# Attention and graph layer on eight cores: x block 0 in two transfers, weights asked for by ScalarE, products on zeros ahead of x, and one instruction for all shifts

## The chip, the cores and the metric

The kernel runs on all 8 cores of one Trainium2 chip. Each core works on its own batch element, and the cores don't talk to each other; all of them start by loading from memory at the same time. The time is that of the slowest core, in device microseconds.

TensorE multiplies matrices out of SBUF into PSUM, ScalarE and VectorE work on SBUF and PSUM, GpSimd on SBUF alone. SyncE (SP) computes nothing here and issues transfers. Each engine runs its own list of instructions in order and waits on semaphores for the others.

## What is computed

```python
def _L0_gnn_ref(x, adj_matrix, Wq, bq, Wk, bk, Wv, bv, Wo, bo, gamma, beta):
    q = (x @ Wq.T + bq).reshape(B, N, H, Dh).transpose(0, 2, 1, 3)
    ...
    scores = jnp.einsum('bhnd,bhjcd->bhnjc', q, kc) / jnp.sqrt(Dh)
    scores = jnp.clip(scores, -10.0, 10.0)
    scores = jnp.where(mask == 0, -10.0, scores)
    attn = jax.nn.softmax(scores, axis=-1)         # over each chunk of 256 keys
    ctx = jnp.einsum('bhnjc,bhjcd->bhnd', attn, vc)
    out = ctx @ Wo.T + bo + x
    return (out - mu) * rsqrt(var + EPS) * gamma + beta

def _L1_gnn_ref(x, W, a, adj):
    h = x @ W
    e = leaky_relu(s1[:, :, None] + s2[:, None, :]) + (1.0 - mask) * -1e9
    return softmax(e, axis=-1) @ h

x = _layernorm(x + _L0_gnn_ref(x, adj, ...))
x = _layernorm(x + _L1_gnn_ref(x, W, a, adj))
```

On each core x is 2048 x 256 in f32, with 4 heads of 64 columns; the adjacency is 2048 x 2048 in int32 and the weights are 256 x 256.

## The kernel before

The 2048 rows are four blocks of 512 (NB), a block is four tiles of 128 (NT), the 256 columns are two tiles of 128 (FT). Every f32 operand of a product is split into an f16 value and an f16 rest, and a product is made in three passes (value by value, rest by value, value by rest; `split_mm`).

The program has three stages. The projections make Q, K and V of all four blocks (TensorE's `xT`, `weight_T`, `qk`, `v`). `attend` runs the first layer over 128 tiles of keys, in each of which TensorE makes the scores, VectorE clips them (`clip`), ScalarE takes the exponential (`exps`), GpSimd makes the rest (`rest`) and TensorE sums (`pv`); its output projection, two normalisations and residuals are laid between these steps. `gat` is the second layer, with its own normalisation. The order on each engine is written out by hand.

At the start SP asks for x block 0, then for the Q and K weights, two biases, the other weights, x blocks 1 to 3 and four rows. GpSimd makes the identity matrices meanwhile (`const_made` counts nine steps), and then waits for x block 1 before it asks for the adjacency. TensorE waits for `const_made`, transposes x block 0 (`xT(0)`, eight transposes into the PSUM tile `C`, a part of `R`), then the two weights. ScalarE rounds the transposed x to `xTh` and the weights to `WTh`, VectorE makes the rests `xTl` and `WTl` (`xT_rest`, `weight_rest`), and `qk(0, 0)` makes Q of block 0 in twelve products of 512 columns. ScalarE and VectorE read that into `Q` (`qk_value`, `qk_rest`).

A normalisation takes the mean and variance of each row on VectorE (`stats`, `mean`), 1 / sqrt(variance + eps) on GpSimd (`rstd`, into `rs`), the shift -mean / sqrt on VectorE (`shifts`, into `nmr`), and on ScalarE the scaled and shifted row (`normalise`). `shifts` runs for kind 0 and kind 1 (the two normalisations of the first layer) three times each, for kind 2 (the second layer) four times, the last of these in the tail; `shifts_half` does one half of block 3 at a time.

Of the kernel before, what the change touches and what calls it, by code (L numbers as in the profile page):

```python
# [21 lines left out]
ALU = mybir.AluOpType  # L22
# [7 lines left out]
P = 128  # L30
# [4 lines left out]
def adj_resnorm_kernel(nc, x, adj, Wq, bq, Wk, bk, Wv, bv, Wo, bo, gamma, beta, W1, a1, out):  # L35
# [3 lines left out]
    FT = F // P  # L39
# [3 lines left out]
    NT = BLK // P  # L43
# [17 lines left out]
    LAG = 2  # L61
    SLOTS = 6

    GLAG = 2
# [6 lines left out]
    with ExitStack() as ctx:  # L71
# [3 lines left out]
        def sem(name):  # L75
            return ctx.enter_context(nc.semaphore(name))
# [19 lines left out]
        xres, x_slots = xin, (xin[:, :, :], x1t[:, :, :], xearly[:, 0, :, :], xearly[:, 1, :, :])  # L96
# [79 lines left out]
        w1_in, bias_in, row_in, const_made = sem("w1_in"), sem("bias_in"), sem("row_in"), sem("const_made")  # L176
        bv_in = sem("bv_in")
        wT_psum, wT_hi, wT_split = sem("wT_psum"), sem("wT_hi"), sem("wT_split")
        wa_made, w1_hi, w1_split, bias_made = sem("wa_made"), sem("w1_hi"), sem("w1_split"), sem("bias_made")
        adj_in = [sem(f"adj_in{n}") for n in range(NB - 1)] + [sem(f"adj_in3_{i}") for i in range(len(small_stages))]  # L180
        adj_T, lim_made = sem("adj_T"), sem("lim_made")
        x_in = [sem(f"x_in{n}") for n in range(NB)]
        xT_psum, xT_hi, xT_split = sem("xT_psum"), sem("xT_hi"), sem("xT_split")
        q_psum, k_psum, v_psum = sem("q_psum"), sem("k_psum"), sem("v_psum")
# [109 lines left out]
        def half(h):  # L294

            return slice(h * NT // 2, (h + 1) * NT // 2)
# [40 lines left out]
        def _(sp):  # L337
            x_v = x.rearrange("b (k t p) f -> (b k) p t f", t=NT, p=P)

            def load_x(n):  # L340

                sp.dma_start(x_slots[n], x_v[n]).then_inc(x_in[n], 16)

            def load_w(i):

                sp.dma_start(wnat[:, i, :, :], (Wq, Wk, Wv, Wo)[i].rearrange("(t p) f -> p t f", p=P)).then_inc(w_in[i], 16)
# [5 lines left out]

            load_x(0)
            load_w(0)
            load_w(1)
            for i, r in enumerate((bq, bk)):
# [49 lines left out]
        def _(pool):  # L406
            for s in from_ahead:
                pool.sem_inc(s, AHEAD)
            pool.memset(ident[:, :], 0.0).then_inc(const_made, 1)
            pool.memset(identb[:, :], 0.0).then_inc(const_made, 1)  # L410
# [192 lines left out]
        def _(act):  # L603
# [153 lines left out]


            act.wait_ge(const_made, 9)
            act.activation(lrz[:, 0:1], lift[:, :], ACT.Exp)  # L760
# [43 lines left out]
        def _(dve):  # L804
# [118 lines left out]
            def shifts_half(kind, g, h):  # L923

                dve.wait_ge(ln_rstd[kind], g + h + 1)
                for t in range(NT)[half(h)]:
                    last = dve.tensor_scalar(nmr[:, t:t + 1], mv[:, t, 0:1], rs[:, 1, t:t + 1], -1.0, ALU.mult, ALU.mult)
                last.then_inc(ln_shift[kind], 1)

            def shifts(kind, g):  # L930

                dve.wait_ge(ln_rstd[kind], g + 1)
                for t in range(NT):
                    last = dve.tensor_scalar(nmr[:, t:t + 1], mv[:, t, 0:1], rs[:, 1, t:t + 1], -1.0, ALU.mult, ALU.mult)
                last.then_inc(ln_shift[kind], 1)

# [318 lines left out]
        def _(pe):  # L1255
            pe.wait_ge(const_made, 9)

            def weight_T(i):
# [39 lines left out]
            def xT(n):  # L1298

                pe.wait_ge(x_in[n], 16)  # L1300
                if n > 0:
                    pe.wait_ge(xT_split, n)
                for ft in range(FT):
                    for t in range(NT):
                        last = pe.transpose(C[:, ft, t * P:(t + 1) * P], x_slots[n][:, t, ft * P:(ft + 1) * P], ident[:, :])
                last.then_inc(xT_psum, 1)
# [217 lines left out]
            def gat_h(n, tiles=range(NT)):  # L1524

                for t in tiles:
# [10 lines left out]
                    ).then_inc(h_psum, 1)  # L1537

            xT(0)
            weight_T(0)  # L1540
# [86 lines left out]
```

## Time and profile before

| | |
|---|---|
| three runs | 493.74, 493.68, 492.42 us; median 493.68 |
| the profiled execution | 491.72 us |
| its spans, cores 0 to 7 | 487.1, 489.7, 489.6, 489.3, 487.1, 489.5, 489.7, 489.9 us |
| busy on core 7 | TensorE 89%, VectorE 82%, GpSimd 71%, ScalarE 65% |
| instructions | 12324 |

A span runs from a core's first to its last instruction. The profiled execution's own time is 1.82 us longer than its longest span. The rows are of core 7 where no other core is named. Busy shares are averages over stages with different limits.

### The profile page before, as it was taken

The numbers are of one execution on the slowest core, as the hardware profiler recorded it, in microseconds if no ns is written. First come the engines' busy times: TensorE is split into PE (matmuls) and PEld (weight loads), VectorE is DVE, ScalarE is ACT, GpSimd is POOL, SyncE is SP. The second block draws the span as 40 slices with busy tenths as digits, with TensorE's granted clock in tenths as the row PEclk, the third lists the DMA queues.
The fourth block names the chain that finished last, engine by engine and source line by source line (L and its number), as shares of the span: only waits on it lengthen the run. The fifth ranks groups of instructions, "written<-read, shape, count | busy, mean of one in ns | idle before, by whom it ended". The sixth has DMA issues, their size and how long they took to land.

```text
span 489.9 us, 12324 instructions; the slowest of 8 cores (487.1 to 489.9 us)
## 1 busy us (share of the span) xinstructions
PE 437.5 (89%) x5211; PEld 317.8 (65%) x5211; DVE 401.1 (82%) x712; ACT 317.5 (65%) x405; POOL 350.2 (71%) x299
## 2 busy tenths in 40 slices
PE   4998999999999989999899999888549999999992
PEld 3564766777776757776667767576317776676781
DVE  2546799999989898999999999979888799784734
ACT  2345867868548868659677557455346867969770
POOL 1342869888898899898897898879734465564661
PEclk9999999999999999999999999999667999999998
DMA  6999501560001034112211010000100000100102
GB/s 170 171 133 138 79 2 22 111 88 1 3 2 44 3 44 88 23 27 42 26 21 44 1 46 1 1 28 17 44 0 1 2 1 1 44 1 0 45 1 86
DMA packets 17238, 19.66 MB, mean 40 GB/s; under 512 B 1312, under 2 KB 15648, under 8 KB 17184
## 3 DMA queue, kind: packets, MB, share of 16 engines
q0 software_dynamic: 7488, 8.39, 12.4%
q1 hardware_dynamic: 9696, 10.49, 7.8%
q8 instruction: 41, 0.67, 0.6%
q14 instruction: 13, 0.11, 0.1%
HBM read 23.07 MB, written 2.10 MB: 51 GB/s over the span
## 4 chain that ended last, share of the span: by engine, by line
PE 48%; DVE 27%; ACT 9%; POOL 8%; issue 5%; DMA 1%; POOLq 0%; ACTq 0%; DVEq 0%
PE R L1372 9%; PE S L1341 9%; DVE probs L871 9%; PE S L1295 5%; POOL prest L477 5%; PE R L1295 4%; DVE R L1055 3%; PE S L1491 3%; PE S L1490 3%; PE S L1492 3%; PE R L1368 3%; ACT probs L642 3%; DVE st L907 2%; PE R L1369 2%; PE R L1469 2%
## 5 line engine op out<-in xcount | busy, mean ns | idle before, releaser
L477 POOL TENSOR_TENSOR prest<-probs 128x1024 f16<-128x1024 f32 x96 | 182.7, 1917 | 40.4 <-ACT probs L642 40.0
L642 ACT ACTIVATE probs<-probs,lift 128x1024 f32<-128x1024 f32 x128 | 145.5, 1148 | 80.6 <-DVE probs L871 80.2
L871 DVE SCALAR_TENSOR_TENSOR probs<-S,limit 128x1024 f32<-128x1024 f32 x128 | 151.2, 1213 | 2.1 <-PE S L1341 1.8
L1341 PE MATMUL S<-Q,K 64*128 64x512 f16 x768 | 96.4, 378 | 10.0 <-DVE probs L871 8.8
L1368 PE MATMUL R<-V,probs 128*128 128x65 f16 x768 | 100.7, 194 | 4.1 <-DVE osb L898 1.6
L1368 PEld LDWEIGHTS R<-V,probs 128*128 128x128 bf16 x768 | 83.6, 113 | 29.9 <-issue 18.2
L1369 PE MATMUL R<-V,probs 128*128 128x64 f16 x768 | 100.6, 194 | 0.0
L1370 PE MATMUL R<-V,prest 128*128 128x65 f16 x768 | 99.4, 192 | 0.0
L1372 PE MATMUL R<-V,probs 128*128 128x65 f32 x512 | 89.7, 288 | 0.0
L1372 PEld LDWEIGHTS R<-V,probs 128*128 128x128 f32 x512 | 76.7, 190 | 0.0
L248 POOL TENSOR_TENSOR prest<-probs 128x1024 f16<-128x1024 f32 x24 | 45.4, 1893 | 39.0 <-ACT probs L750 39.0
L1370 PEld LDWEIGHTS R<-V,prest 128*128 128x128 f16 x768 | 72.4, 99 | 0.0
L1369 PEld LDWEIGHTS R<-V,probs 128*128 128x128 bf16 x768 | 72.0, 98 | 0.0
L1492 PE MATMUL S<-V,prest 128*128 128x257 f16 x256 | 70.5, 275 | 0.0
L1341 PEld LDWEIGHTS S<-Q,K 64*128 64x128 f16 x768 | 30.8, 94 | 51.6 <-DVE probs L871 17.3
L1490 PE MATMUL S<-V,probs 128*128 128x257 f16 x192 | 53.3, 278 | 1.2 <-DVE r L1114 1.2
L1491 PE MATMUL S<-V,probs 128*128 128x256 f16 x192 | 53.8, 280 | 0.0
L711 ACT ACTIVATE R<-K,s 128x512 f32<-128x512 f32 x64 | 42.9, 678 | 11.3 <-DVE probs L1152 11.2
L1055 DVE SCALAR_TENSOR_TENSOR R<-limit,s,R 128x512 f32<-128x512 bf16 x56 | 41.9, 749 | 2.7 <-ACT s L661 2.2
L1152 DVE SCALAR_TENSOR_TENSOR probs<-limit,R 128x512 f32<-128x512 bf16 x48 | 32.6, 681 | 13.1 <-PE R L1469 12.5
L750 ACT ACTIVATE probs<-probs,g_lift 128x1024 f32<-128x1024 f32 x24 | 27.5, 1147 | 12.9 <-DVE probs L1152 12.9
L471 POOL TENSOR_TENSOR ctxs<-ctxs,osb 128x512 f32<-128x512 f32 x24 | 31.0, 1292 | 2.5 <-DVE osb L903 2.5
(173 smaller groups left out, 768.1 us busy)
## 6 DMA issues: line engine op xcount, KB each, us to landing
limit<-adj POOLq DMA_DIRECT2D x12, 512.0 KB, 12.8
xin<-x SPq DMA_DIRECT2D x5, 512.0 KB, 4.0
Q<-x1t SPq DMA_DIRECT2D x4, 512.0 KB, 2.9
out<-x1t SPq DMA_DIRECT2D x3, 512.0 KB, 3.2
probs<-x SPq DMA_DIRECT2D x2, 512.0 KB, 10.1
Q<-adj POOLq DMA_DIRECT2D x4, 256.0 KB, 4.2
x1t<-x SPq DMA_DIRECT2D x1, 512.0 KB, 8.9
WTh<-adj POOLq DMA_DIRECT2D x2, 256.0 KB, 4.1
```

The costliest lines, as they stand in the source:

```text
L477: pool.tensor_tensor(prest[:, t % SLOTS, :, :], probs[:, t % SLOTS, :, :], pbf[:, t % SLOTS, :, :], ALU.subtract).then_inc(pool_rest_made, 1)
L642: act.activation(probs[:, t % SLOTS, :, :], probs[:, t % SLOTS, :, :], ACT.Exp, scale=1.0 / SC, bias=lift[:, 0:1]).then_inc(exped, 1)
L871: dve.scalar_tensor_tensor(probs[:, t % SLOTS, :, :], S[:, t % 2, :, :], -CLIP, limit[:, tile(t), blk(n)].unsqueeze(1).to_broadcast([P, 2, ...
L1055: dve.scalar_tensor_tensor(r, limit[:, m, blk(n)], s12[:, m, 1:2], r, ALU.min, ALU.max).then_inc(run_step, 1)
L1341: last = pe.matmul(S[:, t % 2, e, :], lhsT=K[rows_e, kk, o, m * P:(m + 1) * P], rhs=Q[rows_e, n, qk * FT + o, :], start=(kk, qk) == passes ...
L1368: pe.matmul(o, lhsT=hi, rhs=Vp[:, m, 0, h, :], start=i == 0, stop=False)
L1369: pe.matmul(o[:, 0:DH], lhsT=hi, rhs=Vp[:, m, 1, h, 0:DH], start=False, stop=False)
L1370: last = pe.matmul(o, lhsT=rest, rhs=Vp[:, m, 0, h, :], start=False, stop=i == KT - 1)
L1372: last = pe.matmul(o, lhsT=probs[:, slot, e, cols], rhs=V[:, m, h * DV:(h + 1) * DV], start=i == 0, stop=i == KT - 1)
L1490: pe.matmul(acc[:, 0:F + 1], lhsT=hi, rhs=Vg[:, m, 0, 0:F + 1], start=first, stop=False)
L1491: pe.matmul(acc[:, 1:F + 1], lhsT=hi, rhs=Vg[:, m, 1, 1:F + 1], start=False, stop=False)
L1492: last = pe.matmul(acc[:, 0:F + 1], lhsT=lo, rhs=Vg[:, m, 0, 0:F + 1], start=False, stop=end)
```

## The change

Four edits, of which three concern the first microseconds.

- x block 0 comes in two transfers, two tiles of 128 rows each, with a semaphore each (`x0_in`). `xT(0)` goes tile by tile (both column tiles of a row tile, then the next) and waits for the second transfer only ahead of tile 2.
- The Q and K weights are asked for by ScalarE, as its first two instructions, and no longer by SP.
- TensorE runs eight products of 128x128 by 128x512 zeros (`warm_up`) ahead of everything; they write a part of `R` that is written anew before it is read. GpSimd makes the zeros as its first memset, in a part of `mdiag` that is not used until the second layer. The wait for `const_made` stands behind these products now.
- `shifts` and `shifts_half` do all their columns in one scalar_tensor_tensor, where there was one tensor_scalar for each tile.

```diff
+    WARM = 8
...
-            load_x(0)
-            load_w(0)
-            load_w(1)
+            for h in range(2):
+                sp.dma_start(x_slots[0][:, half(h), :], x_v[0, :, half(h)]).then_inc(x0_in[h], 16)
...
+            pool.memset(mdiag[:, 0, :, :], 0.0).then_inc(zeros_made, 1)
             pool.memset(ident[:, :], 0.0).then_inc(const_made, 1)
...
+            for i in range(2):
+                act.dma_start(wnat[:, i, :, :], (Wq, Wk)[i].rearrange("(t p) f -> p t f", p=P)).then_inc(w_in[i], 16)
             act.wait_ge(const_made, 9)
...
             def shifts(kind, g):
 
                 dve.wait_ge(ln_rstd[kind], g + 1)
-                for t in range(NT):
-                    last = dve.tensor_scalar(nmr[:, t:t + 1], mv[:, t, 0:1], rs[:, 1, t:t + 1], -1.0, ALU.mult, ALU.mult)
-                last.then_inc(ln_shift[kind], 1)
+                dve.scalar_tensor_tensor(nmr[:, :], mv[:, :, 0], -1.0, rs[:, 1, :],
+                                         ALU.mult, ALU.mult).then_inc(ln_shift[kind], 1)
...
-            pe.wait_ge(const_made, 9)
...
             def xT(n):
 
-                pe.wait_ge(x_in[n], 16)
                 if n > 0:
+                    pe.wait_ge(x_in[n], 16)
                     pe.wait_ge(xT_split, n)
-                for ft in range(FT):
-                    for t in range(NT):
-                        last = pe.transpose(C[:, ft, t * P:(t + 1) * P], x_slots[n][:, t, ft * P:(ft + 1) * P], ident[:, :])
+                for t, ft in ([(t, ft) for ft in range(FT) for t in range(NT)] if n > 0 else
+                              [(t, ft) for t in range(NT) for ft in range(FT)]):
+                    if n == 0 and ft == 0 and t % 2 == 0:
+                        pe.wait_ge(x0_in[t // 2], 16)
+                    last = pe.transpose(C[:, ft, t * P:(t + 1) * P], x_slots[n][:, t, ft * P:(ft + 1) * P], ident[:, :])
                 last.then_inc(xT_psum, 1)
...
+            def warm_up():
+
+                pe.wait_ge(zeros_made, 1)
+                zeros = mdiag[:, 0, :, :].rearrange("p t c -> p (t c)")
+                for i in range(WARM):
+                    pe.matmul(O[:, 0, :], lhsT=zeros[:, 0:P], rhs=zeros, start=True, stop=True)
+
+            warm_up()
+            pe.wait_ge(const_made, 9)
             xT(0)
```

SP's list of transfers began so before (`xin` is the place of x block 0, `Q` that of the untransposed weights, `bqk` of the biases):

```order
L342 DMA xin<-x 128x4x256
L346 DMA Q<-L_gnn_Wq 128x2x256
L346 DMA Q<-L_gnn_Wk 128x2x256
L357 DMA bqk<-L_gnn_bq 128x2x1
L357 DMA bqk<-L_gnn_bk 128x2x1
L346 DMA Q<-L_gnn_Wv 128x2x256
```

It begins so now:

```order
L357 DMA xin<-x 128x2x256 x2
L359 DMA bqk<-L_gnn_bq 128x2x1
L359 DMA bqk<-L_gnn_bk 128x2x1
L349 DMA Q<-L_gnn_Wv 128x2x256
L349 DMA Q<-L_gnn_Wo 128x2x256
```

and ScalarE's list begins with the two weights, ahead of its table load:

```order
L763 DMA Q<-L_gnn_Wq 128x2x256
L763 DMA Q<-L_gnn_Wk 128x2x256
L765 ACT_TABLE_LOAD
L765 ACTIVATE lrz<-lift 128x1
L639 ACTIVATE xTh<-R 128x2x512
```

One transfer became two on SP, and two left SP for ScalarE, so what follows on SP stands one place further up.

TensorE's list now begins with the eight products on zeros (`mdiag`), and then goes on as it did (x's transposes, those of the weights, Q's twelve products):

```order
L1547 MATMUL R<-mdiag 128x512 x8
L1308 MATMUL R<-ident,xin 128x128 x8
L1264 MATMUL S<-ident,Q 128x128 x8
L1296 MATMUL S<-xTh,WTh 128x512 x2
L1296 MATMUL S<-xTl,WTh 128x512 x2
```

In attention, VectorE stood so around the shifts of the first normalisation of block 0, between the scaling of one pair of sums (`osb`) and the clipping of the next two score tiles (`probs`):

```order
L879 RECIPROCAL rz<-R 128x8
L900 TENSOR_TENSOR R<-R,rz 128x2x4x64
L903 TENSOR_TENSOR osb<-R,osb 128x2x4x64
L934 TENSOR_SCALAR nmr<-mv,rs 128x1 x4
L871 SCALAR_TENSOR_TENSOR probs<-S,limit 128x1024 x2
```

It stands so now:

```order
L884 RECIPROCAL rz<-R 128x8
L905 TENSOR_TENSOR R<-R,rz 128x2x4x64
L908 TENSOR_TENSOR osb<-R,osb 128x2x4x64
L937 SCALAR_TENSOR_TENSOR nmr<-mv,rs 128x4
L876 SCALAR_TENSOR_TENSOR probs<-S,limit 128x1024 x2
```

Four instructions became one in the same place.

## Rows read from the trace of the kernel before

**Rows 1.** The list of cores.

```profile
core 0: 487.1 us, clock 0.971
core 1: 489.7 us, clock 0.971
core 2: 489.6 us, clock 0.971
...
core 7: 489.9 us, clock 0.971
```

**Rows 2.** Chain that ended last, core 2, 0 to 20 us: start, us, what.

```profile
0.73 6.82 DMA xin<-x
7.54 0.14 issue
7.68 1.96 PE R L1305 x8
...
9.66 1.03 ACT xTh L636
...
12.59 2.78 PE S L1295 x12
...
15.46 1.28 ACT Q L630 x2
```

**Rows 3.** Chain that ended last, core 1, 0 to 20 us.

```profile
0.73 6.61 DMA xin<-x
...
15.26 1.27 ACT Q L630 x2
```

**Rows 4.** Chain that ended last, core 7, 0 to 60 us.

```profile
0.73 4.33 DMA xin<-x
...
10.11 4.93 PE S L1295 x12
...
15.13 1.27 ACT Q L630 x2
```

**Rows 5.** Chain that ended last, core 0, 0 to 20 us.

```profile
12.51 1.27 ACT Q L630 x2
```

**Rows 6.** Timeline of core 2, 17 to 21 us: start, us, instructions, [idle before].

```profile
17.22 3.22 POOL L426 DMA_DIRECT2D limit<-adj  x4 [13.67 <-DMA x1t<-x]
...
20.23 1.04 PE L1305 MATMUL R<-ident,x1t 128*128 128x128 f32 x8
```

**Rows 7.** Core 2's timeline and transfers (KB, us to landing), then core 1's transfers.

```profile
1.22 0.50 SPq L346 DMA_DIRECT2D Q<-L_gnn_Wq  x1
1.76 0.46 SPq L346 DMA_DIRECT2D Q<-L_gnn_Wk  x1
...
Q<-L_gnn_Wq SPq DMA_DIRECT2D x1, 256.0 KB, 7.0
Q<-L_gnn_Wk SPq DMA_DIRECT2D x1, 256.0 KB, 7.1
...
Q<-L_gnn_Wq SPq DMA_DIRECT2D x1, 256.0 KB, 6.8
```

**Rows 8.** Timeline, 0 to 26 us, GpSimd's first memset of the program.

```profile
2.13 0.20 POOL L409 MEMSET ident<- 128x128 f32 x1 [1.70 <-issue]
```

**Rows 9.** Chain, pieces of the shifts; groups by form (count, busy, mean ns).

```profile
157.67 0.48 DVE nmr L934 x4
...
297.69 0.48 DVE nmr L934 x4
...
409.54 0.45 DVE nmr L934 x3
...
484.74 0.46 DVE nmr L934 x3
...
L1084 DVE SCALAR_TENSOR_TENSOR abq<-msm 128x4 f32<-128x4 f32 x4 | 0.7, 164 | 0.0
```

**Rows 10.** The page, busy time of each engine.

```profile
PE 437.5 (89%) x5211; PEld 317.8 (65%) x5211; DVE 401.1 (82%) x712; ACT 317.5 (65%) x405; POOL 350.2 (71%) x299
```

More of the change, by code:

```diff
@@ L177, in adj_resnorm_kernel @@
         bv_in = sem("bv_in")
+        zeros_made = sem("zeros_made")
         wT_psum, wT_hi, wT_split = sem("wT_psum"), sem("wT_hi"), sem("wT_split")
@@ L182, in adj_resnorm_kernel @@
         x_in = [sem(f"x_in{n}") for n in range(NB)]
+        x0_in = [sem(f"x0_in_half{h}") for h in range(2)]
         xT_psum, xT_hi, xT_split = sem("xT_psum"), sem("xT_hi"), sem("xT_split")
@@ L925, in shifts_half @@
                 dve.wait_ge(ln_rstd[kind], g + h + 1)
-                for t in range(NT)[half(h)]:
-                    last = dve.tensor_scalar(nmr[:, t:t + 1], mv[:, t, 0:1], rs[:, 1, t:t + 1], -1.0, ALU.mult, ALU.mult)
-                last.then_inc(ln_shift[kind], 1)
+                dve.scalar_tensor_tensor(nmr[:, half(h)], mv[:, half(h), 0], -1.0, rs[:, 1, half(h)],
+                                         ALU.mult, ALU.mult).then_inc(ln_shift[kind], 1)
             def shifts(kind, g):
                 dve.wait_ge(ln_rstd[kind], g + 1)
-                for t in range(NT):
-                    last = dve.tensor_scalar(nmr[:, t:t + 1], mv[:, t, 0:1], rs[:, 1, t:t + 1], -1.0, ALU.mult, ALU.mult)
-                last.then_inc(ln_shift[kind], 1)
+                dve.scalar_tensor_tensor(nmr[:, :], mv[:, :, 0], -1.0, rs[:, 1, :],
+                                         ALU.mult, ALU.mult).then_inc(ln_shift[kind], 1)
             def mix_rest(g, o):
```

## Prediction

> **What bounds the kernel now.** I read the list of cores first, because the time is that of the slowest one. Six of the eight end within 0.6 us of each other, the last at 489.9 us, and two end at 487.1 ([rows 1] has three of the six and one of the two). So a change counts only if it helps every one of the six, and I ask what sets the two apart.
>
> The chain of work that ended last answers it at its very beginning. On core 2 it starts with the transfer of x block 0, which lands at 7.54 us; then TensorE transposes the block (7.68), ScalarE rounds it (9.66), VectorE makes its rest and behind it that of the Q weights, TensorE makes Q of block 0 in twelve products (12.59, 2.78 us) and ScalarE reads Q at 15.46 [rows 2]. The reader should see that nothing else stands between x's landing and 15.46: every engine waits for the one before it. Core 1 is the same, with x landing at 7.34 and Q read at 15.26 [rows 3]. Core 7 is another case: its x lands at 5.06, but the same twelve products take 4.93 us, so Q is read at 15.13 [rows 4]. Core 0 reads Q at 12.51 [rows 5].
>
> Now subtract that moment from each core's span [rows 1]: 474.6 (core 0), 474.4 (core 1), 474.1 (core 2), 474.8 (core 7). It is nearly one number. What the first 15 us win or lose is therefore still there at the end, and the two early cores are early for this reason alone. The cores lose in two ways: x late (cores 1 and 2), or x in time and a slow first Q (core 7).
>
> The second way is TensorE's clock. 4.93 us for twelve products of 512 columns is 0.41 us each, 2.78 us is 0.23: the two levels, 1.2 and 2.4 GHz. The eight transposes show them too, 1.96 us on core 2 at 7.68 and 1.04 us for the next block at 20.23 [rows 2, 6]. Both cores did the same sixteen transposes and then waited; on core 2 the clock was up at the products, on core 7 it was not. The Trainium skill ("TensorE: Matmul & The Clock Gate", Part 1) says that the low level is the default, that sustained activity lifts it, and that the moment varies with where the first products fall; the two cores agree with it.
>
> The profiled execution took 491.72 us, 1.82 us more than its longest span. The three other runs have a median of 493.68, 1.96 us above it. If core 2 met core 7's clock, it would lose 4.93 - 2.78 = 2.15 us and end at 491.75 + 1.82 = 493.6: I read the slower runs as that coincidence, which no row proves.
>
> **x in two transfers, weights from ScalarE.** In the kernel before, SP asked for x first and for the Q and K weights at 1.22 and 1.76 us; on core 2 they landed 7.0 and 7.1 us later, at 8.22 and 8.86 [rows 7]. That is 512, 768 and 1024 KB of one queue. Now SP asks for two halves of 256 KB, and ScalarE for the weights at the same time. No row shows two queues at once. If they take turns, x's second half comes where the Q weights came before, as the third of four quarters: 8.22 us on core 2, and 1.22 + 6.8 = 8.02 on core 1 [rows 3, 7]. That is later than whole x came. If x's queue is served as if alone, it comes at x's old 7.54; if the weights go first, at 8.86. I take 8.22, since the two queues start together and the parts are of equal size.
>
> The Trainium skill ("DMA: Bandwidth & Descriptors", "Issuing engines are not separate DMA queues") says that requests of SP and ScalarE run on the same 16 engines and interleave, and that asking from several saves the sequencer's time only. By that rule x would not come sooner at all, which is my first rival; no row here can show it, since only SP asked before.
>
> What the halves do win is that four of the eight transposes are done when the second half lands. The remaining four take 0.52 us at the high clock (half of 1.04) or 0.98 at the low one (half of 1.96). From the end of the transposes to Q's reading core 2 took 15.46 - 9.64 = 5.82 us [rows 2]; it stays, since the weights' own branch (transposes, rounding) lies under ScalarE's and VectorE's work on x. With 0.14 us from landing to TensorE's start as before, core 2 reads Q at 8.22 + 0.14 + 0.52 + 5.82 = 14.70, or 15.16 with slow transposes, against 15.46; core 1 at 14.50 or 14.96 against 15.26. Their spans become 488.8 and 488.9, or 489.3 and 489.4.
>
> **Products on zeros.** They wait for GpSimd's first memset, which starts at 2.13 us, where the ident memset of 0.20 us stood [rows 8]. The zeros are four times as wide, so 0.2 to 0.8 us. Eight products at core 7's 0.41 take 3.3 us, so they end between 5.6 and 6.2. On core 2 that is before x's halves are in: they cost nothing. On core 7, where x landed at 5.06, they push the transposes back by up to 1 us; even if all eight then run at the low clock, it ends them near 8.0, reads Q near 13.8 with fast products, and ends at 13.8 + 474.8 = 488.6, no longer last. So core 7's way of losing is gone if TensorE is up at the first Q product, and I expect it: TensorE is busy from 2.5 us on, against 5.20 before, with the same wait before Q. Whether it is up as early as 8.4 us, for the four transposes on core 2, is open, since its products end at 6 and it idles until the halves come; I take the middle of the two.
>
> That makes the front worth 489.9 - 489.2 = 0.7 us. Bounds: x's second half at 7.54 gives 0.7 more, so 1.4; the weights first and slow transposes, 8.86 + 0.14 + 0.98 + 5.82 = 15.80 on core 2, give 489.9 again and so nothing.
>
> The other engines have room. ScalarE's two requests (0.5 us each, by SP's own [rows 7]) push its table load back by 1 us, and its first work on core 2 is at 9.66 [rows 2]. GpSimd's constants come later by the one memset and are asked for behind the zero products. x block 1 lands on core 2 at 17.22, is wanted at 20.23 before and near 19.5 now [rows 6], and SP asks for it one request earlier; were that room gone, each further us would be lost whole. The adjacency's load follows that landing and is not wanted before the projections of all four blocks are done.
>
> **One instruction for the shifts.** Four instructions of one column took 0.48 us on the chain [rows 9], 0.12 us each. One scalar_tensor_tensor of 128x4 has a row, 0.164 us [rows 9], no longer than one of these lasts; it takes the place of four, so three steps of 0.12, 0.36 us, go. On the chain of core 7 such a group stands five times in attention, from 157.67 to 297.69, once at 409.54 in the second layer, and once in the tail at 484.74 [rows 9], where nothing runs beside it. The two halves of block 3 save one step each, 0.12. TensorE is busy for 89% of the span [rows 10] and may take over at once; so I count half of the five (0.9), half of the one at 409 (0.2), half of the two halves (0.1), and the tail whole (0.4): 1.6 us. Bounds: the tail alone, 0.4, or all of them, 7 x 0.36 + 0.24 = 2.8.
>
> **Sum:** 491.72 - 0.7 - 1.6 = 489.4 us. Against the median of 493.68 that is 0.9% less, part of it because the clock's coincidence on a late core should no longer happen. Under 0.3%, 1.5 us, this measurement can hardly be told from no change.
>
> **Rivals.**
> A. The transfers win nothing: the weights go ahead of x, and TensorE takes over wherever VectorE is shortened. 491.72 - 0 - 0.4 = 491.3. For it: one set of transfer engines, and TensorE's busy share; against it: the five groups stand on the chain. Chance 0.14.
> B. The zero products don't do what they are for: on some late core the clock is low again when Q starts, because TensorE idled from 6 us to past 8. Then 2.15 us come on top: 491.6 with the shifts as forecast, 492.8 with the tail alone. For it: core 7 was low after 4.9 us of transposes and waiting; against: that core started from nothing. Chance 0.17.
> C. Slower: x's second half comes behind even the later weights on a late core, and its transposes and Q run at the low clock. With the forecast's shifts, 495.2 us (0.3% over the median) needs a span of 495.0 before the shifts, so Q read at 20.5 on core 1, so x in at 20.5 - 5.82 - 2.15 - 0.98 - 0.14 = 11.4 us. From there on the change loses, one for one. The K weights, the last of the megabyte, landed at 8.86, so this needs 2.5 us more than any row shows. Chance 0.04.
>
> **How the numbers follow.** The forecast has 0.62, A 0.14, B 0.17, C 0.04, and 0.03 is left below the bounds. The low end is both bounds at once, 491.72 - 1.4 - 2.8 = 487.5; the high end, 491.8, takes in A and the better part of B. The limit for "faster" is 492.2: the forecast, A and half of B lie under it, less something for a median that moves with x's landing: 0.82. B's rest and that something make 0.13; slower is C and a trifle, 0.05.
>
> **What would show it.** Right: x's second half lands on cores 1 and 2 near 8.1 us; the first twelve Q products take 2.8 us on all eight cores; Q is read before 15.2 on each; span less that moment falls to about 473; the shift is one instruction of about 0.2 us at each place, and the tail from the last statistics is 0.4 shorter. Wrong: a core with 4.9 us for those products, x's half past 9 us, or zero products that still run when both halves are in on the late cores. The sum fails most easily at the half that I counted of the shifts, which no row prices, and at x's landing beside a second queue.

## The result, and the profile after

The changed kernel took 504.04 us (median; 502.17 to 506.64) against 493.16 for the kernel before in the same comparison: ratio 1.0224, 95% interval 1.0183 to 1.0266. It is slower, and by more than the worst rival had. In some executions of several kernels here, the one before included, the cores of one die ran long at a lower clock; ratios and times below leave those out.

The list of cores of the profiled execution, as in [rows 1], and the page's busy times, as in [rows 10]:

```profile
core 0: 504.6 us, clock 0.949
core 1: 500.0 us, clock 0.959
core 2: 500.7 us, clock 0.959
...
core 7: 502.2 us, clock 0.952
...
PE 445.9 (88%) x5204; PEld 323.4 (64%) x5219; DVE 406.2 (80%) x680; ACT 318.2 (63%) x405; POOL 351.5 (70%) x300
```

No engine is the bound by share. TensorE's busy time is 8 us longer, of which the products on zeros are 3.4 (on core 6), and its mean granted clock fell from 0.971: work ran at a low clock somewhere. VectorE has 32 instructions fewer than before and is busy 5 us longer.

**The shifts.** The new instruction's group on core 6 (duration minimum, median, maximum in ns), and its neighbours in the timeline of that core, at 184, 421 and 500 us:

```profile
L937 DVE SCALAR_TENSOR_TENSOR nmr<-mv,rs x10: 151/1390/1860, 158.1 to 500.0; 128x4 f32<-128x4 f32 x10
...
184.09 1.05 POOL L446 TENSOR_TENSOR rs<-rs,mhalf 128x4 f32<-128x4 f32 x1
185.13 1.88 POOL L480 TENSOR_TENSOR prest<-probs 128x1024 f16<-128x1024 f32 x1
185.18 1.86 DVE L937 SCALAR_TENSOR_TENSOR nmr<-mv,rs 128x4 f32<-128x4 f32 x1 [0.56 <-POOL rs L446]
187.07 1.09 ACT L675 ACTIVATE x1t<-r,nmr,rs 128x256 f32<-128x256 f32 x2 [1.85 <-DVE nmr L937]
188.23 0.82 PE L1344 MATMUL S<-Q,K 64*128 64x512 f16 x6 [1.73 <-DVE probs L876]
...
421.46 1.89 POOL L251 TENSOR_TENSOR prest<-probs 128x1024 f16<-128x1024 f32 x1
421.52 1.85 DVE L937 SCALAR_TENSOR_TENSOR nmr<-mv,rs 128x4 f32<-128x4 f32 x1 [0.92 <-POOL rs L446]
...
500.04 0.16 DVE L937 SCALAR_TENSOR_TENSOR nmr<-mv,rs 128x4 f32<-128x4 f32 x1 [1.47 <-POOL rs L446]
```

Same instruction, same shape: 0.16 us in the tail, 1.86 at 185 us. At 185, GpSimd's power (L446) ends, and two things follow on its end: the shift on VectorE, which a semaphore releases, and GpSimd's own next instruction, a subtraction of 128x1024, which waits for nothing more. The subtraction is first by 0.05 us, and the shift ends when the subtraction ends. Five of the ten full shifts are held so (185, 261, 421, 453, 481 us), a sixth for 0.93 us (338). Kind 0's shifts and the one in the tail meet no such start and take 0.15. ScalarE then waits 1.85 us for the shift, the clipping queued behind it on VectorE is late, and TensorE idles 1.73 us for its scores' place.

In the kernel before the four one-column instructions stood beside the very same subtraction on core 7, and were not held:

```profile
184.65 1.89 POOL L477 TENSOR_TENSOR prest<-probs 128x1024 f16<-128x1024 f32 x1
184.70 0.58 DVE L934 TENSOR_SCALAR nmr<-mv,rs 128x1 f32<-128x1 f32 x4 [0.56 <-POOL rs L443]
186.46 0.82 PE L1341 MATMUL S<-Q,K 64*128 64x512 f16 x6 [0.45 <-DVE probs L871]
```

**The clock in attention.** Busy times of core 6 by stretches; the column behind POOL is the granted clock:

```profile
180.00:185.00 5.00, 5.00 (x97) 3.29 (x94) 4.51 (x7) 5.00 (x5) 4.88 (x5) 1.00 0.00 0
185.00:190.00 5.00, 2.96 (x55) 1.74 (x51) 4.79 (x5) 3.11 (x5) 4.92 (x6) 1.00 0.11 9
190.00:195.00 5.00, 5.00 (x41) 4.87 (x40) 2.40 (x3) 4.54 (x6) 2.74 (x2) 0.50 0.83 204
195.00:200.00 5.00, 5.00 (x29) 2.74 (x28) 3.83 (x6) 1.56 (x2) 3.55 (x3) 0.50 0.00 0
200.00:205.00 5.00, 5.00 (x73) 3.94 (x74) 2.92 (x5) 1.97 (x4) 2.40 (x2) 0.97 0.31 47
...
270.00:275.00 5.00, 5.00 (x31) 3.38 (x32) 2.13 (x4) 0.60 (x1) 3.44 (x3) 0.50 0.00 0
```

Behind the idle stretch, TensorE runs at the low level (0.50 of 2.4 is 1.2 GHz) for some ten microseconds, and so again behind the shift held at 261 us. Before, all such stretches of core 7 between 180 and 275 us have 1.00. Four cores (0, 4, 6, 7) have both falls, the others only the second. Falls as such are not new: between the two layers (from about 343 us) and in the tail (from about 483) the kernel before has them on all eight cores.

**The front.** Core 2's timeline, then its transfers, answering to [rows 2, 7]:

```profile
2.72 3.59 PE L1547 MATMUL R<-mdiag 128*128 128x512 bf16 x8 [2.72 <-POOL mdiag L411]
6.10 1.06 PE L1308 MATMUL R<-ident,xin 128*128 128x128 f32 x4
7.46 1.12 PE L1308 MATMUL R<-ident,xin 128*128 128x128 f32 x4 [0.30 <-DMA xin<-x]
...
11.55 0.60 PE L1296 MATMUL S<-xTh,WTh 128*128 128x512 f16 x2 [1.98 <-DVE WTl L813]
...
13.57 1.06 PE L1296 MATMUL S<-xTh,WTh 128*128 128x512 f16 x2
...
xin<-x SPq DMA_DIRECT2D x2, 256.0 KB, 5.7
...
Q<-L_gnn_Wq ACTq DMA_DIRECT2D x1, 256.0 KB, 5.6
Q<-L_gnn_Wk ACTq DMA_DIRECT2D x1, 256.0 KB, 6.6
```

x's second half landed at 7.42 us, the first Q product started at 11.55 (12.59 before), and the gain was lost in the products: TensorE had idled 1.98 us ahead of them, the first ones ran at the high rate (0.60 for a row of two), the next at the low one (1.06), and Q was read at 16.11, later than before. Six of the eight cores took 4.3 to 4.6 us from the first Q product to Q's reading, cores 4 and 7 took 2.86.

### The profile page after: what moved, and what is told of

It reads as the page before. It is cut to its first block, busy times and chain, and to the rows that moved or that the text cites. A ratio compares the mean times of both kernels' runs of the same rounds, so it can differ in the third digit from the quotient of the medians.

```text
span 504.8 us, 12295 instructions; the slowest of 8 cores (500.0 to 504.8 us)
## 1 busy us (share of the span) xinstructions
PE 445.9 (88%) x5204; PEld 323.4 (64%) x5219; DVE 406.2 (80%) x680; ACT 318.2 (63%) x405; POOL 351.5 (70%) x300
## 4 chain that ended last, share of the span: by engine, by line
PE 46%; DVE 26%; POOL 9%; ACT 9%; issue 7%; DMA 1%; POOLq 0%; ACTq 0%; SPq 0%; DVEq 0%
PE R L1375 10%; PE S L1344 9%; DVE probs L876 9%; PE S L1296 5%; POOL prest L480 5%; PE R L1296 4%; DVE R L1058 3%; PE R L1371 3%; PE S L1493 2%; DVE st L912 2%; PE S L1494 2%; DVE probs L1155 2%; PE S L1495 2%; PE R L1372 2%; PE R L1373 2%
## 5 line engine op out<-in xcount | busy, mean ns | idle before, releaser
L1344 PE MATMUL S<-Q,K 64*128 64x512 f16 x768 | 99.5, 388 | 12.6 <-DVE probs L876 11.3
L1371 PE MATMUL R<-V,probs 128*128 128x65 f16 x768 | 102.0, 196 | 4.0 <-DVE osb L903 1.6
L1371 PEld LDWEIGHTS R<-V,probs 128*128 128x128 bf16 x768 | 85.3, 115 | 31.0 <-issue 18.5
L1375 PE MATMUL R<-V,probs 128*128 128x65 f32 x512 | 95.0, 299 | 0.0
L1375 PEld LDWEIGHTS R<-V,probs 128*128 128x128 f32 x512 | 81.0, 200 | 0.0
L1372 PEld LDWEIGHTS R<-V,probs 128*128 128x128 bf16 x768 | 72.8, 99 | 0.0
```

The lines of the kernel that those rows point to most:

```text
L1344: last = pe.matmul(S[:, t % 2, e, :], lhsT=K[rows_e, kk, o, m * P:(m + 1) * P], rhs=Q[rows_e, n, qk * FT + o, :], start=(kk, qk) == passes ...
L1371: pe.matmul(o, lhsT=hi, rhs=Vp[:, m, 0, h, :], start=i == 0, stop=False)
L1372: pe.matmul(o[:, 0:DH], lhsT=hi, rhs=Vp[:, m, 1, h, 0:DH], start=False, stop=False)
L1375: last = pe.matmul(o, lhsT=probs[:, slot, e, cols], rhs=V[:, m, h * DV:(h + 1) * DV], start=i == 0, stop=i == KT - 1)
```

## Experiments

Two measures are used beside the ratio. The first is the moment at which ScalarE reads Q of block 0. The second is a core's span less that moment, which was 474.1 to 474.8 us on the eight cores before: it leaves the front out. E1, E4, E7, E8 change the front; the others start from the kernel before unless said otherwise.

**E1, the front alone.**

```diff
-                dve.scalar_tensor_tensor(nmr[:, :], mv[:, :, 0], -1.0, rs[:, 1, :],
-                                         ALU.mult, ALU.mult).then_inc(ln_shift[kind], 1)
+                for t in range(NT):
+                    last = dve.tensor_scalar(nmr[:, t:t + 1], mv[:, t, 0:1], rs[:, 1, t:t + 1], -1.0, ALU.mult, ALU.mult)
+                last.then_inc(ln_shift[kind], 1)
```

> The changed kernel with the old four one-column shift instructions: only the three edits of the first microseconds are left. Theory 1 (the loss comes from the single shift instruction, which is held for 1.85 us wherever GpSimd starts its subtraction just before it, after which TensorE idles and its granted clock falls): no shift instruction over 0.25 us on any core, no stretch of granted clock near 0.50 between 150 and 300 us, mean granted clock back near 0.97 (0.949 to 0.959 in the changed kernel, 0.971 before), and a time between 490 and 494. Rival 1 (the first microseconds move the phase of TensorE's clock, or the extra products use up something that the clock pays for later; the shifts are innocent): the falls at 190 and 265 us stay and the time is 498 to 505. Of the front alone: if the clock is again low at the first Q products on cores 0 to 3, 5 and 6 (4.1 to 4.5 us for the twelve, as in the changed kernel), Q is read at 15.5 to 16.1 on the late cores against 14.7 to 15.5 before, and the time is within 1 us of before.

Ratio 0.9991 (0.9981 to 1.0002), spans 486.4 to 490.9, clock 0.968 to 0.975; span less Q 473.4 to 475.6. No loss: the shifts are to blame. The last core, 7, is the only one with slow Q products (4.55 us, Q read at 16.25).

**E2, the shifts alone.** The kernel before with the change's two functions for shifts.

> The kernel before with only the shifts made one instruction; its first microseconds are the old ones. Theory 1: the instruction takes 0.15 us where GpSimd is idle or already in another phase (kind 0), and 1.85 us at 185, 261, 421, 452 and 481 us where GpSimd's subtraction starts 0.05 us ahead of it; the granted clock falls to 0.50 for about 10 us behind 185 or 261 on some or all cores, and the time is 498 to 505. Rival 1 (the front is to blame): at most 492, no clock falls, even if the instruction is slow in places. Rival 2 (both are needed, the fall happens only with the front's phase): stalls of 1.85 us but no falls, 494 to 497.

Two runs took 503.25 and 502.93 us against 492.69. Shifts 151 to 1861 ns; span less Q 483.9 to 485.1 on all cores. Theory 1 holds, and the front is not needed for it.

**E3 and E5, GpSimd waits for the shift.** E3 has a wait at every shift; E5 only where the subtraction follows at once:

```diff
                 pool.tensor_tensor(rs[:, 1, :], rs[:, 0, :], mhalf[:, :], ALU.pow).then_inc(ln_rstd[kind], 1)
+                if kind > 0:
+                    pool.wait_ge(ln_shift[kind], g + 1)
```

> The kernel of the second run, but GpSimd waits, right behind the power that makes 1/sqrt, until VectorE has made the shift, and only then starts its next subtraction. The same instructions run, only the overlap of the two is gone. Theory 1 (the overlap holds VectorE's instruction): the shift takes 0.15 to 0.2 us at every place, no clock falls, and the time is within 2 us of before, 490 to 494 (GpSimd loses at most 0.3 us at each of ten places). Rival (the form itself is slow at these places, by its strided input or by what VectorE does ahead of it): 1.8 us stays and the time is 498 to 505 as in the second run.

> The kernel before with the single shift instruction, and GpSimd waiting for it only for kinds 1 and 2, where its next subtraction would start beside it; for kind 0 GpSimd goes on as before. In the third run the wait at kind 0 cost GpSimd up to 2.9 us at four places, because VectorE comes to that shift late. Theory 1 (overlap is the only trouble): shift 0.15 to 0.2 us everywhere, GpSimd loses about 0.3 us at each of seven places (0.28 us in the third run), no granted clock near 0.50 between 150 and 300 us, time 490.5 to 493.5. Rival (a wait of GpSimd costs as much wherever it stands, since TensorE's sums wait for its subtraction): 495 to 499.

E3: the shift takes 150 to 164 ns everywhere, so overlap is what holds it, but the ratio is 1.0122 (1.0089 to 1.0155). My time for it was wrong. GpSimd's waits on core 4, 150 to 320 us (total, times, longest), then pieces of that core's timeline and a stretch of busy times (the column behind POOL is the granted clock):

```profile
POOL prest L478 <- DVE nmr L933: 6.3, 4, 2.9
...
235.84 1.89 POOL L478 TENSOR_TENSOR prest<-probs 128x1024 f16<-128x1024 f32 x1
236.36 6.76 DVE L973 TENSOR_TENSOR r<-r,rows 128x1024 f32<-128x1024 f32 x1
238.27 3.75 POOL L478 TENSOR_TENSOR prest<-probs 128x1024 f16<-128x1024 f32 x2
244.75 0.23 PE L1367 MATMUL R<-V,probs 128*128 128x65 f16 x1 [5.07 <-DVE ctxs L904]
...
245.00:250.00 5.00, 5.00 (x33) 3.58 (x33) 3.98 (x8) 2.88 (x3) 3.09 (x3) 0.50 0.02 5
```

For kind 0 VectorE comes to the shift late, so GpSimd waits up to 3 us where nothing had collided. That moved its subtractions, and the hold came back on another instruction: VectorE's product with gamma (`r<-r,rows`, two tensors in SBUF) starts 0.52 us behind a subtraction and takes 6.76 us, past three of them; on this core it takes 1.22 in every other run. TensorE idles 5.07 us, and the granted clock falls on all eight cores, with no shift held. How much of E3's loss is the waiting itself no run separates. E5 leaves the waits of kind 0 out, and gains: 0.9958 (0.9945 to 0.9971), span less Q 471.7 to 473.2. Core 0 of E5:

```profile
182.19 0.16 DVE L934 SCALAR_TENSOR_TENSOR nmr<-mv,rs 128x4 f32<-128x4 f32 x1 [0.56 <-POOL rs L443]
182.44 1.89 POOL L479 TENSOR_TENSOR prest<-probs 128x1024 f16<-128x1024 f32 x1 [0.28 <-DVE nmr L934]
```

**E6 and E11, what kind of instruction is held.** One tensor read in place of two, same place, same width. E6 leaves the factor 1 / sqrt out of the shift, E11 that and the sign:

```diff
+                dve.tensor_scalar(nmr[:, :], mv[:, :, 0], -1.0, None, ALU.mult).then_inc(ln_shift[kind], 1)
```

```diff
+                dve.tensor_reduce(nmr[:, :], mv[:, :, 0:1], AX.X, ALU.add).then_inc(ln_shift[kind], 1)
```

> The kernel before with the shift as one instruction of 128x4 that reads one tensor only (minus the mean; the factor 1/sqrt is left out of the shift, so the output differs), at the same places, behind the same waits. Theory 1 as sharpened by the trace (what is held beside GpSimd's subtraction is an instruction with two inputs in SBUF): 0.1 to 0.25 us at every place, beside the same subtractions, no clock fall, and a time that shows what one instruction in place of four is worth by itself: by the sum on record 1.6 us (ratio 0.997), by its bounds 0.4 to 2.8 us (0.994 to 0.999). Rival (any instruction over four strided columns is held, whatever it reads): 1.8 us stays and the time is 498 to 505.

> The kernel before with the shift as one reduction over an axis of length one (128x4 from 128x4x1; the sign and the factor 1/sqrt are left out, so the output differs): one tensor read, four columns, the same places and waits. The run with one tensor_scalar of one input was held like the two-input form (1.87 us), so the number of inputs alone is not what decides. Theory 1a (what is held is an instruction that can use the second pair of ports shared with GpSimd, be it for a second input or, as a tensor_scalar of an even number of f32 columns, for a faster mode; a reduction cannot): 0.1 to 0.25 us at every place, no clock fall, 489 to 493. Rival 1b (every instruction of VectorE over more than one column is held beside GpSimd's subtraction): 1.8 us stays, 498 to 505. The Trainium skill (SBUF - State Buffer, Who interferes with whom) is on the side of 1a: a reduction never contends on this chip by it.

Cores 0 of E6 and of E11:

```profile
L931 DVE TENSOR_SCALAR nmr<-mv x10: 158/1398/1868, 157.5 to 495.5; 128x4 f32<-128x4 f32 x10
```

```profile
L931 DVE TENSOR_REDUCE nmr<-mv x10: 145/156/159, 159.4 to 484.1; 128x4 f32<-128x4 f32 x10
```

E6 refuted my sharpened theory: with one input it is held just the same, ratio 1.0207 (1.0184 to 1.0231). E11 refuted the other explanation, that four columns are enough: the reduction starts 0.04 us behind the subtraction and takes 0.16; ratio 0.9965 (0.9949 to 0.9982). So neither the width nor the count of inputs decides alone: beside the same subtraction a tensor_scalar of four columns is held and a reduction of four columns is not. Whether the old tensor_scalar of one column goes free for its width, or for its scalars from memory, no run here tells. The Trainium skill ("SBUF — State Buffer", "Who interferes with whom") says that GpSimd's only SBUF ports are VectorE's second pair, held for a whole instruction by whoever starts first, and that VectorE wants that pair with two inputs in SBUF against a GpSimd instruction that reads SBUF, or, for a tensor_scalar, in a mode that uses both ports; a reduction never does. All three rows agree with it (1.86, 1.87 and 0.16 us). That E6's instruction ran in that mode no row shows.

**E13 and E14, one kind at a time.** The single instruction for kind 2 alone, and for kind 1 alone (with the halves of block 3):

```diff
+                if kind == 2:
+                    dve.scalar_tensor_tensor(nmr[:, :], mv[:, :, 0], -1.0, rs[:, 1, :],
+                                             ALU.mult, ALU.mult).then_inc(ln_shift[kind], 1)
+                else:
```

> The kernel before with the single shift instruction for kind 2 alone (second layer and tail). Three of its four are held 1.85 us beside GpSimd's subtraction, the one in the tail is not. If a held instruction without a clock fall costs about what the starts of later shifts showed in the changed kernel (1.0, 0.8 and 1.3 us behind the three), span less the moment of Q is 474.5 + 3.1 - 0.4 = 477.2; no clock fall before 300 us. If the clock falls here too, or each costs its whole 1.7 us, 479 to 483.

> The kernel before with the single shift instruction for kind 1 alone (first layer, with the halves of block 3). Held at about 185 and 261 us for 1.86 us and at 338 us for 0.9 us. If the held instructions cost 1.3 us each and one fall of the granted clock 4.7 us, span less the moment of Q is 474.5 + 2.6 + 4.7 = 481.8 on cores with one fall, 486.5 with two, and 477 without any; together with the run for kind 2 alone that makes the 10 us of the run with all of them. If falls come without held instructions, or the stalls alone make it, the numbers differ from these by more than 2 us.

E13: ratio 1.0046 (1.0027 to 1.0065), span less Q 476.3 to 477.8, with 477.2 the middle, as worked out; no fall in attention. E14: 1.0156 (1.0136 to 1.0176), span less Q 481.2 to 482.4 on seven cores, and 477.6 on core 3. These are stretches of core 3, then of core 5, behind the shift held near 260 us:

```profile
260.00:265.00 5.00, 5.00 (x51) 3.55 (x48) 3.36 (x5) 4.58 (x6) 3.31 (x2) 0.72 0.26 105
265.00:270.00 5.00, 5.00 (x62) 3.93 (x60) 4.60 (x7) 2.01 (x3) 4.32 (x4) 1.00 0.00 0
```

```profile
260.00:265.00 5.00, 3.72 (x26) 2.01 (x26) 4.97 (x6) 4.96 (x7) 2.87 (x2) 0.71 0.00 0
265.00:270.00 5.00, 5.00 (x36) 4.43 (x35) 1.20 (x4) 1.59 (x3) 3.74 (x2) 0.50 0.26 105
```

Both have held shifts; core 3 is back at 1.00 by 265, core 5 stays low. So a long fall costs about 4.3 us more than a short one, 481.9 (the middle of the seven) - 477.6, and the changed kernel's cores give much the same for one long fall more: 484.5 to 484.9 with one fall, 489.0 to 489.2 with two. The loss adds up: from 474.6, kind 2 adds 2.6 and kind 1 adds 7.3, which makes 484.5; the middle of E2's cores is 484.4. Kind 1's 7.3 is 3.0 for held instructions and a short fall, and 4.3 more for a long one.

**E4, more products on zeros ahead of Q.** E1, with eight more behind the transposes of the weights:

```diff
             weight_T(1)
+            for i in range(FILL):
+                pe.matmul(O[:, 0, :], lhsT=mdiag[:, 0, 0, :], rhs=mdiag[:, 0, :, :].rearrange("p t c -> p (t c)"), start=True, stop=True)
```

> The first run's kernel (old shifts, new front) with eight more products on zeros between the transposes of the weights and the first Q products, where TensorE idled for about 2 us. Theory F (TensorE's idling between the transposes and Q lets the clock fall): the twelve Q products take 2.8 us on all eight cores against 4.1 to 4.5 on six of them in the changed kernel, Q is read 1.2 to 1.7 us earlier on those cores, and the time is 1 to 1.7 us below the first run's. Rival (the clock is not up even then, or the extra products push Q back): the twelve products stay at 4 us or start later by up to 1 us, and the time is no better than the first run's.

Ratio 0.9964 (0.9951 to 0.9977). TensorE's rows on core 5, whose x was the last:

```profile
7.93 0.66 PE L1311 MATMUL R<-ident,xin 128*128 128x128 f32 x4 [1.13 <-DMA xin<-x]
8.43 1.04 PE L1267 MATMUL S<-ident,Q 128*128 128x128 f32 x8
9.30 1.89 PE L1558 MATMUL R<-mdiag 128*128 128x512 bf16 x8
11.57 0.61 PE L1299 MATMUL S<-xTh,WTh 128*128 128x512 f16 x2 [0.37 <-DVE WTl L814]
```

The idle stretch ahead of Q is 0.37 us in place of 2, the Q products take 2.86 us on all eight cores, and Q is read by 14.43.

**E7 and E8, zeros alone, transfers alone.** E7 has `warm_up` and its memset, E8 the two transfers, ScalarE's requests and the transposes tile by tile.

> The kernel before with only the eight products on zeros (and the later wait for the constants). x comes whole from SP as before, 4.6 to 7.5 us. If the zero products lift the clock for the transposes: eight transposes in 1.04 to 1.3 us instead of 1.94, so Q's products start 0.6 to 0.9 us earlier on cores with late x; on cores with early x the zeros end at 6.1 and push the transposes back by up to 1.4 us. If the clock is still up at Q: 2.87 us from the first Q product to Q's reading on all cores, otherwise 4.3 to 5.0 on some. Time within 1 us of before (ratio 0.997 to 1.002).

> The kernel before with only x block 0 in two transfers, the weights asked for by ScalarE, and the transposes tile by tile; no zeros. If x's second half lands where the profile of the changed kernel has it (6.1 to 7.7 us, against 4.6 to 7.5 for whole x before), only four transposes at the low level (0.98 us) follow it and Q's products start 10.0 to 11.5; the clock at Q is as often low as before (4.3 to 5.0 us on three or four cores), so Q is read at 15.0 to 16.0 on the slowest core: time within 1 us of before (0.998 to 1.002). If the transfers alone carried the first run's gain, its ratio 0.999 comes again or better; if the zeros did, this one is at 1.000 to 1.002.

E7: 0.9991 (0.9976 to 1.0007); the eight transposes, 1.94 us on every core before, took 1.06 to 1.94. E8: two runs, 493.12 and 492.23 us against 493.33, too few for an interval; Q was slow on more cores than I expected, and read later. Per kernel, the latest core's first Q product, the latest reading of Q, and the cores with over 4.2 us between the two:

| | first Q product | Q read | slow Q products |
|---|---|---|---|
| before | 12.59 | 15.46 | 3 of 8 |
| E7, zeros | 11.92 | 16.47 | 2 of 8 |
| E8, transfers | 12.07 | 16.80 | 6 of 8 |
| E1, front | 11.70 | 16.25 | 1 of 8 |
| the change | 11.55 | 16.11 | 6 of 8 |
| E4, front and more zeros | 11.57 | 14.43 | 0 of 8 |

Each edit brings the latest of the first products forward by 0.5 to 1 us, and neither decides their rate: over nine profiled executions with the old front, 33 of 72 cores were slow there, over three with the new one (the change, E1, E15) 8 of 24, over three with more zeros (E4, E10, E12) none of 24.

**E15, the changed kernel with E5's wait.**

> The changed kernel with one line more: GpSimd waits for the shift at kinds 1 and 2 before its next subtraction. If the hold is the only thing that the forecast missed in the shifts, span less the moment of Q falls to 471.7 to 473.2 (the forecast said about 473), no clock falls in attention, and the time is between 489 and 491.5, the upper end if the clock is again down at the first Q products of some late core; ratio 0.993 to 0.997. If something else of the change costs time, it stays over 493.

490.48 us against 493.09, ratio 0.9954 (0.9937 to 0.9970). Span less Q is 471.8 to 473.4. The longest span, 487.8, is core 3's, the one with slow Q products (4.41 us). Not all of the gain in span less Q is the shifts'. Busy times of cores 4 and 5, in the second layer:

```profile
358.00:385.00 27.00, 22.63 (x142) 15.02 (x143) 23.88 (x46) 18.53 (x27) 11.37 (x6) 0.77 0.01 2
358.00:385.00 27.00, 22.83 (x151) 15.26 (x152) 24.25 (x47) 19.81 (x28) 11.76 (x7) 0.82 0.00 1
```

The kernel before has a granted clock of 0.75 to 0.77 there on all eight cores. In E15, cores 2, 4, 6 and 7 have 0.76 or 0.77 and a span less Q of 472.8 to 473.4; the other four have 0.81 or 0.82 and 471.8 to 472.1. In E1, with the old shifts, the same split goes with 474.6 to 475.6 and 473.4 to 473.6. So at a like clock the shifts gain about 1.5 us on the kernel before and 1.6 to 1.9 on E1. Why some cores' fall there is shorter, no run shows.

**E9, E10 and E12, versions that win.** E9 gives the shift to GpSimd:

```diff
+                pool.tensor_scalar(nmr[:, :], mv[:, :, 0], -1.0, None, ALU.mult)
                 pool.tensor_scalar(rs[:, 0, :], mv[:, :, 1], EPS, None, ALU.add).then_inc(ln_eps[kind], 1)
...
+                pool.wait_ge(ln_rstd[kind], g + 1)
+                pool.tensor_tensor(nmr[:, :], nmr[:, :], rs[:, 1, :], ALU.mult).then_inc(ln_shift[kind], 1)
```

> The kernel before with the shift made by GpSimd itself: minus the mean in front of the power, one product of 128x4 right behind it; VectorE has no shift any more. GpSimd pays two small instructions at each of twelve places (a one-input one of 128x4 has a row of 0.23 us there; the product lies between that and the 1.05 us of the power), VectorE loses the idle 0.5 us before the shift and its 0.5 us. If GpSimd's subtractions are what TensorE's sums wait for next (14 to 19 us of GpSimd's waiting for ScalarE say it has room in attention): 490 to 492. If the product takes the power's 1.05 us: GpSimd is the later one, 493 to 495. No stall can arise since no such instruction of VectorE is left: no clock fall in either case.

> The fourth run (new front with eight more products on zeros ahead of Q) together with the fifth (single shift instruction, GpSimd waiting for it for kinds 1 and 2). The two act at different places: the front decides when Q is read, the shifts what comes after. If they add up: span less the moment of Q 471.7 to 473.2 as in the fifth run, Q read at 13.1 to 14.4 on all cores as in the fourth, spans 485 to 487.5, time 488 to 489.5, ratio 0.990 to 0.994. If they don't: no better than 490.5.

> The fourth run together with the shift made by GpSimd. If the shift on GpSimd gains or loses against four instructions on VectorE, this ratio stands to the fourth run's 0.9964 as the run with the shift on GpSimd alone stands to 1; against the version with GpSimd's wait it is the better one if GpSimd's product is shorter than its wait of 0.3 us.

E9: 0.9944 (0.9927 to 0.9961), span less Q 471.1 to 471.8; GpSimd's two additions on core 0:

```profile
L441 POOL TENSOR_SCALAR nmr<-mv x10: 243/248/255, 151.1 to 477.2; 128x4 f32<-128x4 f32 x10
```

```profile
L446 POOL TENSOR_TENSOR nmr<-nmr,rs x10: 198/198/203, 152.9 to 479.0; 128x4 f32<-128x4 f32 x10
```

With E4's front, E12 (E5's wait) gives 489.20 us, 0.9925 (0.9912 to 0.9937), and E10 (E9's shift) 488.94, 0.9920 (0.9907 to 0.9933), against 492.96. The two can't be told apart; the parts add up. Both beat the kernel before and the changed one.

## Why the prediction was wrong

**The step that failed** is the price of the new shift: "One scalar_tensor_tensor of 128x4 has a row, 0.164 us [rows 9], no longer than one of these lasts; it takes the place of four". That row (L1084) stands where GpSimd is between instructions: its four executions in the kernel before start at 359.1, 383.9, 412.9 and 442.5 us, and GpSimd's next subtraction starts 0.22 us or more behind them, or not near at all. At five of the shift's places GpSimd has started a subtraction 0.05 us earlier, on the end of the same power, and there the price is 1.86. I took the duration of a form from one place to another and did not ask what runs beside it at the other; the rule of the Trainium skill quoted at E6 and E11 was there to ask it. The trace of the kernel before shows such a case, a product of two tensors in SBUF, on core 7:

```profile
73.33 0.41 DVE L814 TENSOR_TENSOR xin<-x1t,cTl 128x256 f32<-128x256 f32 x1
...
77.31 1.27 POOL L471 TENSOR_TENSOR ctxs<-ctxs,osb 128x512 f32<-128x512 f32 x1
77.49 1.36 DVE L814 TENSOR_TENSOR xin<-x1t,cTl 128x256 f32<-128x256 f32 x1
```

It takes 0.41 us with GpSimd idle at its start, and 1.36 when it starts 0.18 us behind GpSimd's addition.

**The clock behind it.** The prediction worked with TensorE's clock in the first 15 us alone, and priced no fall after that. In attention, idle stretches of 1.73 and 2.18 us (core 6, behind the shifts at 185 and 261 us) were followed by falls of about ten us, each worth 4.3 us or so, more than the held instruction itself cost. No rival had a hold or a fall, and they make the loss: about 10 us behind Q with one fall, 14.5 with two.

**The shifts' worth without the hold** came out as counted. E15 against the kernel before moves span less Q from 474.6 to 472.4, 2.2 us, with GpSimd's waits paid, and about 1.5 where the clock in the second layer is alike; 1.6 were counted. The time moves by 2.6 us where the sum had 2.3. E5 and E11 give 0.42% and 0.35% for the shifts alone, 2.1 and 1.7 us. That the half fits is partly luck, as no row priced it. The part of rival A that hides the shifts (0.4 us left) is out; its other part, that the transfers win nothing, is not. The tail saved 0.30 us, not 0.4 (0.46 in [rows 9], 0.16 now).

**x's landing:** the forecast had the order right and the time too late. On all eight cores of the changed kernel the halves of x and the two weights landed in turns, as the forecast took it (core 2: x 5.93, Q weights 6.29, x 7.42, K weights 7.86); the second half came at 7.42 on core 2 and 6.48 on core 1, where 8.22 and 8.02 were forecast; the latest was 8.03, on core 7 of E1. The rule of the Trainium skill weighed in the prediction ("DMA: Bandwidth & Descriptors", "Issuing engines are not separate DMA queues") agrees: the two engines' transfers interleave, and on the latest core the second half came no sooner (7.66) than whole x had (7.54). I put the gain in the products' start down to the four transposes already done. What I did not count is that on cores where x had been early (4.6 us), the half came up to 3 us later (7.66 on core 0).

**The zero products** went the way of rival B, "the clock is low again when Q starts", but not for its reason. The idle time that mattered was not that from 6 to 8 us, it was the 2 us between the weights' transposes and Q, which E4 filled. The step "TensorE is busy from 2.5 us on, against 5.20 before, with the same wait before Q", from which I expected the clock up at Q, missed that this same wait was enough for the clock to be down again. Its price, 1.7 us (4.55 against 2.86), was set at 2.15.

**What the front was worth** is 0.4 us by E1, with an interval that reaches zero, against 0.7: in each of the three profiled executions with this front some core still has slow Q products, and the slowest core counts. E4 shows 1.8 us once none has.

How the clock's falls choose their cores stays open. In the changed kernel the one behind 185 us came on four cores and the one behind 260 us on all eight; in E14 the first came on core 1 alone, and the second was short on cores 1 and 3. In attention they stand behind idle stretches of TensorE of 1.7 to 2.2 us (in E3 of 5.07, and of 1.09 on core 0), and not behind each of these.

## What to carry to other kernels

Price a new instruction at the place where it will stand: look in the timeline for what the other engine starts at the same moment, above all GpSimd beside VectorE. A form that is four times shorter alone can be held for the neighbour's whole length, and a wait that cures one place can move the hold to another. Before shortening a step, ask also whether a stall of two microseconds there would leave TensorE idle: the clock that falls behind it can cost more than the stall. Products on zeros laid into the idle time held it up in the front; in attention no run has them.

## What the runs showed of the hardware that was not expected

A tensor_scalar of 128x4 with one tensor input is held beside GpSimd's subtraction for 1.87 us, four tensor_scalar of one column with scalars from memory are not (0.58 us for the four), and a reduction of 128x4 is not (0.16). A product of two tensors of 128x1024 was held past three subtractions, 6.76 us in place of 1.22 (E3).

The granted clock and the rate of products are two things in the first microseconds. On core 2 of the changed kernel the granted clock has 1.00 while four transposes take 1.12 us at 7.46, the low rate, and then 0.50 from about 12.1 to 15.5 us, after the products had already run at the high rate. Here are two of its stretches:

```profile
8.00:9.00 1.00, 1.00 (x8) 1.00 (x7) 0.00 (x0) 0.38 (x1) 0.00 (x0) 1.00 1.12 330
...
13.00:14.00 1.00, 1.00 (x4) 0.29 (x2) 0.00 (x0) 0.00 (x0) 0.00 (x0) 0.50 1.11 326
```

The low rate at core 7's first Q products before the change stands with a granted clock of 1.00, that on core 2 after the change with 0.50. So it is throughout: of the cores with slow first products, nine of the ten in kernels with zeros have 0.50 there, and none of the 39 in kernels without. I read the one as a clock not yet raised and the other as one taken back; no row tells them apart.
